# A two-layer interaction tower: first tile reordered and loaded in parts, and one layer-0 product laid out as two half-height products

## What was changed

- Layer 0 takes six full products with 124 rows (117, and 7 spare rows that hold further pairs of fields) and a rest, `LEFT`. The rest's pairs (32 fields by 2 shifts) fill 64 partitions; its first 512 columns lie in partitions 0 to 63 and its second 512 in 64 to 127. VectorE forms it in one 128x512 multiply, and TensorE takes it in two matmuls of 64 rows each, into two banks. The six products keep their shape but for the rows. Each half loads four more blocks for the rest and three of 7 rows.
- Layer 0 has an accumulator of its own for each half.
- Tile 0 is gathered and transposed in two batches (32 fields, 7 fields), and its x loads are split in an early and a late part.
- Layer 1 of (0,0) runs directly behind layer 0 of (0,0); layer 0 of (0,1) follows and then layer 0 of (1,0). Its x copies lie in rooms of `t_tiles` and `feat_a` that are still free. Tile 1 is transposed later in layer 1 of (0,0), and staged behind all of that layer's high parts.

```diff
-SHIFT_BASE_STEP = [(9, 1), (24, 1), (18, 2), (24, 3), (4, 3)]
+SHIFT_BASE_STEP = [(0, 1), (3, 1), (6, 1), (0, 0), (17, 0)]
 NX = len(SHIFT_BASE_STEP)
-X_ORDER = (0, 2, 1, 3, 4)
-XROWS = max(b + s * (GROUPS - 1) for b, s in SHIFT_BASE_STEP) + F
+X_ORDER = (3, 0, 1, 2, 4)
+LEFT = (NX, NX)
+LEFT_SHIFTS = (18, 19)
+LEFT_ROWS = 32
+HALF = P // NBANK
...
+SPARE = F - LEFT_ROWS
+SPARE_FROM = {0: LEFT_ROWS, 3: (LEFT_ROWS + LEFT_SHIFTS[0]) % F, 4: (LEFT_ROWS + LEFT_SHIFTS[1]) % F}
+SPARE_PAIRS = ((0, 3), (0, 4))
+ROWS0 = P0 + SPARE
...
+BATCHES = ((0, PIECES - 1), (PIECES - 1, PIECES))
+FIELDS_IN = [(lo * P // D, min(hi * P // D, F)) for lo, hi in BATCHES]
+EARLY_ROWS = {j: FIELDS_IN[0][1] - base - step * (GROUPS - 1) for j, (base, step) in enumerate(SHIFT_BASE_STEP)}
...
-UNITS0 = [[(0, 2)], [(0, 3), (1, 3), (2, 3)], [(0, 4), (1, 4), (2, 4)]]
+UNITS0 = [[LEFT], [(0, 3), (1, 3), (2, 3)], [(0, 4), (1, 4), (2, 4)]]
...
+        spare_head, spare_right = t_tiles[:, 1], feat_a[:, 0:COLS]
+        spare_lefts = feat_a[:, COLS:2 * COLS].rearrange("p (a c) -> p a c", c=BANK)
...
-        ps_x = ps("ps_x", [P, HALVES * COLS])
-        ps_0 = ps("ps_0", [P, COLS])
+        ps_x = ps("ps_x", [P, COLS])
+        ps_0 = [ps(f"ps_0{h}", [P, COLS]) for h in range(HALVES)]
         ps_1 = ps("ps_1", [P, COLS])
...
+        def left_view(i, h, side, q):
+            rows = x_dram[i]
+            shift, apart = ((0, 0), (LEFT_SHIFTS[0], LEFT_SHIFTS[1] - LEFT_SHIFTS[0]))[side]
+            return bass.AP(rows.tensor, rows.offset + shift * (D * P) + h * COLS + q * BANK,
+                           [[D * P, LEFT_ROWS], [apart * D * P, len(LEFT_SHIFTS)], [1, BANK]])
...
+            def load_first_x():
+                def left(side):
+                    for q in range(NBANK):
+                        sp.dma_start(left_tiles[q * HALF:(q + 1) * HALF, side, :], left_view(0, 0, side, q))\
+                            .then_inc(first_left, 16)
+                def spares(j):
+                    sp.dma_start(head_tiles[P0:ROWS0, j, :], spare_view(0, 0, j)).then_inc(first_x[j], 16)
+                def part(j, begin, end):
+                    sp.dma_start(x_tiles[begin * GROUPS:end * GROUPS, j, :], x_part_view(j, begin, end))\
+                        .then_inc(first_x[j], 16)
+                sp.wait_ge(first_written[0], 32)
+                left(0)
+                for j in X_ORDER:
+                    part(j, 0, EARLY_ROWS[j])
+                for j in EARLY_SPARES:
+                    spares(j)
+                sp.wait_ge(first_written[1], 16)
+                left(1)
+                for j in X_ORDER:
+                    part(j, EARLY_ROWS[j], F)
+                    if j in SPARE_FROM and j not in EARLY_SPARES:
+                        spares(j)
...
+                for side, q, view in lefts:
+                    sp.dma_start(left_tiles[q * HALF:(q + 1) * HALF, side, :], view).then_inc(left_loaded, 16)
                 for j in X_ORDER:
                     sp.dma_start(x_tiles[:, j, :], views[j]).then_inc(x_loaded[j], 16)
-            def load_s(i, h, done=None, turn=None):
+                    if j in SPARE_FROM:
+                        sp.dma_start(head_tiles[P0:ROWS0, j, :], spares[j]).then_inc(x_loaded[j], 16)
...
-            write_x(0)
-            load_x(0, 0)
-            load_s(0, 0)
-            load_x(0, 1, C0.units)
-            write_y(0, 0)
+            write_first_x()
+            load_first_x()
+            load_first_s(S_FREE[0][0])
             load_t(0, 0)
-            write_y(0, 1)
+            load_first_s(S_FREE[1][0])
+            load_second_x()
+            load_second_s(*S_FREE[0])
+            write_x(1)
+            load_x(1, 0, FIRST_L1.units)
+            load_second_s(*S_FREE[1])
             load_t(0, 1)
-            def tile(i, first=False):
+            load_x(1, 1, L1_ODD.units)
+            write_y(1, 0)
+            load_t(1, 0)
+            load_s(1, 0, 0, L1_ODD)
...
+            def left_part(acc, slot, first):
+                weights = w0_sb[:, PLAIN0.index(LEFT), :]
+                for q in range(NBANK):
+                    rows = slice(q * HALF, (q + 1) * HALF)
+                    mm = nc.tensor.matmul(acc[:, q * BANK:(q + 1) * BANK], weights[rows], unit_ring[rows, slot, 0, :],
+                                          start=first, stop=False)
+                mm.then_inc(plains_used, 1)
...
+            for n in range(len(BATCHES)):
+                transpose_first(n, emb[0])
...
-            layer0_odd(0)
-            layer1_even(0, hook=lambda: next_x(1, 1, 16 * F))
+            layer1_even(0, FIRST_L1, hook=lambda: next_x(1, 1, 16 * F), hook_at=2)
+            layer0_odd(0, FIRST_L0_ODD)
             layer0_even(0)
             layer1_odd(0)
-            with pe.Fori(0, (TILES - EMBS) // EMBS) as turn:
+            layer0_odd(1)
...
+            highs1(0, FIRST_L1, slice(None))
+            act.wait_ge(first_written[0], 32)
+            act.wait_ge(first_written[1], 16)
+            stage_x(1)
+            evacuate1(0, FIRST_L1, 0)
+            evacuate0(0, FIRST_L0_ODD, 0, 1, write=True)
+            highs1(0, L1_ODD, slice(0, AHEAD))
+            evacuate0(0, L0_EVEN, 1, 0)
+            move_sums0(0)
+            highs1(0, L1_ODD, slice(AHEAD, None))
+            evacuate1(0, L1_ODD, 1)
...
+            def form_left(slot, lefts):
+                nc.vector.tensor_tensor(unit_ring[:, slot, 0, :], lefts[:, 0, :], lefts[:, 1, :],
+                                        ALU.mult).then_inc(units_formed, 1)
...
-            layer0(0, L0_ODD, 0, 1, previous=STEPS0)
-            layer1(0, L1_EVEN, 0, sums_of(None, 0), previous=STEPS0 + STEPS0)
-            layer0(0, L0_EVEN, 1, 0)
-            layer1(0, L1_ODD, 1, joins_of(0))
+            layer1(0, FIRST_L1, 0, previous=STEPS0)
+            layer0(0, FIRST_L0_ODD, 0, 1)
+            layer0(0, L0_EVEN, 1, 0, previous=STEPS1 + STEPS0)
+            layer1(0, L1_ODD, 1, ((lambda: sum0(0),), (), (lambda: join_sums0(0),)), STEPS0 + STEPS0, reduce_at=0)
```

More of the change, by code:

```diff
@@ L255, in interaction_kernel @@
         gathered = [sem(f"gathered{n}") for n in range(EMBS)]
+        first_gathered = [sem(f"first_gathered{n}") for n in range(len(BATCHES))]
+        first_transposed = sem("first_transposed")
+        first_staged = sem("first_staged")
+        first_written = [sem(f"first_written{n}") for n in range(len(BATCHES))]
+        first_x = [sem(f"first_x{j}") for j in range(NX)]
+        first_left = sem("first_left")
+        second_x = [sem(f"second_x{j}") for j in range(NX)]
+        second_left = sem("second_left")
         gather_begun = sem("gather_begun")
@@ L311, in x_view, with x_part_view, spare_view @@
                            [[D * P, F], [step * D * P, GROUPS], [1, COLS]])
+        def x_part_view(j, begin, end):
+            base, step = SHIFT_BASE_STEP[j]
+            rows = x_dram[0]
+            return bass.AP(rows.tensor, rows.offset + (base + begin) * (D * P),
+                           [[D * P, end - begin], [step * D * P, GROUPS], [1, COLS]])
+        def spare_view(i, h, j):
+            rows = x_dram[i]
+            return bass.AP(rows.tensor, rows.offset + SPARE_FROM[j] * (D * P) + h * COLS,
+                           [[D * P, SPARE], [1, COLS]])
+        def left_view(i, h, side, q):
+            rows = x_dram[i]
+            shift, apart = ((0, 0), (LEFT_SHIFTS[0], LEFT_SHIFTS[1] - LEFT_SHIFTS[0]))[side]
+            return bass.AP(rows.tensor, rows.offset + shift * (D * P) + h * COLS + q * BANK,
+                           [[D * P, LEFT_ROWS], [apart * D * P, len(LEFT_SHIFTS)], [1, BANK]])
         def s_view(i, h, k):
@@ L342, in write_x, with write_first_x, to @@
                 sp.dma_start(again, x_stage[:, 0:AGAIN, :]).then_inc(x_written, 16)
-            def load_x(i, h, last_use=None):
-                written = i * (16 * X_WRITES) + 16 * X_WRITES
+            def write_first_x():
+                def to(line, count):
+                    return x_dram[0, line:line + count * P].rearrange("(t p) b -> p t b", p=P)
+                sp.wait_ge(first_staged, 1)
+                sp.dma_start(to(0, PIECES - 1), x_stage[:, 0:PIECES - 1, :]).then_inc(first_written[0], 16)
+                sp.dma_start(to(XD, AGAIN), x_stage[:, 0:AGAIN, :]).then_inc(first_written[0], 16)
@@ new lines, in load_second_x @@
+            def load_second_x():
+                for q in range(NBANK):
+                    for side in range(2):
+                        sp.dma_start(spare_lefts[q * HALF:(q + 1) * HALF, side, :], left_view(0, 1, side, q))\
+                            .then_inc(second_left, 16)
+                for j in X_ORDER:
+                    tile = spare_right if j == NX - 1 else spare_head[:, j, :]
+                    sp.dma_start(tile[0:P0, :], x_view(0, 1, j)).then_inc(second_x[j], 16)
+                    if j in SPARE_FROM:
+                        sp.dma_start(tile[P0:ROWS0, :], spare_view(0, 1, j)).then_inc(second_x[j], 16)
```

(149 more changed lines are left out.)

81 lines of the change are left out of this document (54 added, 27 removed).

## What the kernel has to compute

```python
def _cin_layer(h, h0, W, b):
    z = jnp.einsum('bhd,bmd->bhmd', h, h0)
    z = z.reshape(z.shape[0], -1, z.shape[-1])
    y = jnp.einsum('oc,bcd->bod', W, z) + b[None, :, None]
    return jax.nn.relu(y)
e = jnp.stack([tbl_0[ids[:, 0]], ..., tbl_38[ids[:, 38]]], axis=1)   # 2048 x 39 x 16
y0 = _cin_layer(e, e, W0, b0)                                         # 128 outputs
direct1 = _cin_layer(y0[:, :64], e, W1, b1)                           # 128 outputs
z = jnp.sum(jnp.concatenate([y0[:, 64:], direct1], axis=1), axis=-1)
h = jnp.concatenate([z, dense_ctx], axis=1)
h = jnp.maximum(h @ W_top1 + b_top1, 0.0)
h = jnp.maximum(h @ W_top2 + b_top2, 0.0)
return h @ W_top3
```

## Baseline

| | before |
|---|---|
| time, median of 3 runs | 1537.43 us (1536.2 to 1538.57) |
| time of the profiled execution | 1536.87 us |
| its span in the profile | 1534.9 us |
| TensorE busy (matmul) | 1445.9 us, 94% |
| VectorE busy | 1409.7 us, 92% |
| ScalarE busy | 546.1 us, 36% |
| GpSimd busy | 1035.8 us, 67% |
| moved by DMA | 254.53 MB, mean 166 GB/s |

### Its profile

How to read it: one execution, slowest core, us unless ns; L and a number is a source line. 1 busy time by engine, 2 the same in 40 slices (tenths; PEclk the granted TensorE clock), 3 DMA queues, 4 the chain that set the end, 5 groups by cost and what they waited for, 6 DMA issues and landing times.

```text
span 1534.9 us, 14836 instructions
## 1 busy us (share of the span) xinstructions
PE 1445.9 (94%) x4384; PEld 818.7 (53%) x4384; DVE 1409.7 (92%) x1006; ACT 546.1 (36%) x452; POOL 1035.8 (67%) x643
## 2 busy tenths in 40 slices
PE   0189999999999999999999999999999999999999
PEld 0035555555555555555555555555555555555557
DVE  1068999999999999999999999999999999999972
ACT  0022434334333343334233343333233333343346
POOL 7788888888888886798888888885988860000000
PEclk9989999999999999999999999999999999999999
DMA  2478877777777877667768877676667776564500
GB/s 68 107 182 208 196 184 183 184 176 181 184 169 185 195 184 180 176 172 178 183 171 193 191 185 185 157 185 189 173 171 197 183 182 187 161 178 117 151 0 1
DMA packets 105999, 254.53 MB, mean 166 GB/s; under 512 B 19169, under 2 KB 47697, under 8 KB 105962
## 3 DMA queue, kind: packets, MB, share of 16 engines
q1 hardware_dynamic: 85530, 248.83, 62.6%
q0 software_dynamic: 20448, 5.45, 4.5%
HBM read 236.50 MB, written 17.70 MB: 166 GB/s over the span
## 4 chain that ended last, share of the span: by engine, by line
DVE 44%; PE 26%; issue 20%; DMA 5%; POOL 2%; DVEq 1%; SPq 1%; ACT 0%; POOLq 0%; ACTq 0%
DVE unit_ring L778 31%; PE ps L449 16%; DVE low_ring L817 11%; PE ps L459 7%; DMA s_tiles<-x_rows 3%; POOL emb L418 2%; DVE feat_a L862 2%; DMA x_tiles<-x_rows 2%; DVE direct_sums L855 1%; DMA y_rows<-hidden 1%; PE ps L557 0%; PE ps L559 0%; PE ps L558 0%; DVEq L796 0%; PE ps_x L559 0%
## 5 line engine op out<-in xcount | busy, mean ns | idle before, releaser
L418 POOL DMA_INDIRECT emb<-in_tbl,ids_ring x624 | 1026.6, 1645 | 190.1 <-issue 190.1
L449 PE MATMUL ps<-unit_ring,w_sb 128*128 128x512 f32 (+1 forms) x2176 | 986.4, 597 | 27.4 <-DVE unit_ring L778 25.2
L778 DVE TENSOR_TENSOR unit_ring<-s_tiles,t_tiles 128x1024 f32<-128x1024 f32 (+1 forms) x512 | 740.2, 1489 | 0.9 <-DMA s_tiles<-x_rows 0.2
L449 PEld LDWEIGHTS ps<-unit_ring,w_sb 128*128 128x128 f32 (+1 forms) x2176 | 411.7, 191 | 457.6 <-issue 413.2
L637 ACT ACTIVATE high_ring<-unit_ring 128x1536 fp32r<-128x1536 f32 (+1 forms) x256 | 323.8, 1271 | 554.0 <-DVE unit_ring L778 549.3
L817 DVE TENSOR_TENSOR low_ring<-unit_ring,high_ring 128x1536 fp32r<-128x1536 f32 (+1 forms) x256 | 381.4, 1490 | 6.3 <-ACT high_ring L637 6.3
L459 PE MATMUL ps<-high_ring,w_high 128*128 128x512 f32 x640 | 353.7, 553 | 3.6 <-DVE low_ring L817 3.6
L778 DVE TENSOR_TENSOR unit_ring<-x_tiles 117x1536 f32<-117x1536 f32 (+1 forms) x160 | 253.0, 1650 | 70.3 <-DMA x_tiles<-x_rows 70.3
L459 PE MATMUL ps<-low_ring,w_high 128*128 128x512 f32 x640 | 251.9, 394 | 0.0
L459 PE MATMUL ps<-high_ring,w_low 128*128 128x512 f32 x640 | 249.2, 389 | 0.0
L459 PEld LDWEIGHTS ps<-high_ring,w_high 128*128 128x128 f32 x640 | 120.6, 188 | 82.1 <-issue 57.2
(11 more groups left out here) (39 smaller groups left out, 196.8 us busy)
## 6 DMA issues: line engine op xcount, KB each, us to landing
s_tiles<-x_rows SPq DMA_DIRECT2D x160, 512.0 KB, 9.8
x_tiles<-x_rows SPq DMA_DIRECT2D x160, 468.0 KB
t_tiles<-y_rows SPq DMA_DIRECT2D x128, 512.0 KB, 8.1
emb<-in_tbl,ids_ring POOLq DMA_INDIRECT x624
x_rows<-x_stage SPq DMA_DIRECT2D x32, 256.0 KB, 2.4
y_rows<-hidden SPq DMA_DIRECT2D x32, 256.0 KB, 6.7
x_tiles<-in_wt SPq DMA_DIRECT2D x2, 512.0 KB, 7.5
x_rows<-x_stage SPq DMA_DIRECT2D x16, 56.0 KB, 2.0
```

The lines of the kernel that those rows point to most:

```text
L418: nc.gpsimd.indirect_dma_start(out=emb[i % EMBS][:, f * D:(f + 1) * D], out_offset=None, in_=tables[f], in_offset=bass.IndirectOffsetOnAxi ...
L449: mm = nc.tensor.matmul(acc[:, q * BANK:(q + 1) * BANK], weights[:, order.index(pair), :], unit_ring[0:rows, slot, n * len(banks) + at, :] ...
L778: nc.vector.tensor_tensor(out[:, 0:len(unit) * len(banks), :], operand(left, [a for a, _ in unit]), operand(right, [b for _, b in unit]), ...
```

## Expected

TensorE and VectorE were both taken as full, so both had to be relieved. From 1537.4 us, 10 (8 to 12 over 15.4 tiles) and 3 at the beginning come off: about 1524 us, range 1513 to 1536.

## On the chip

The kernel needs nearly the same time, 0.46% more.

With the whole change the kernel takes 1543.83 us (median of 7, 1542.31 to 1544.81) against 1537.47 us (7 runs, 1536.2 to 1538.57): a ratio of 1.0046, 95% interval 1.0036 to 1.0055. It is slower by about 6.4 us. The forecast was 1524 us.

The account below looks back on a forecast made before the run.

Parts of the forecast that it names:

- Two full engines, both relieved, so that a tile gets shorter: Full stretch, 86.69 us a tile: shorter only if TensorE and VectorE are both relieved; VectorE saves 1.07 us, floor about 85.6.
- How far the two 64-row matmuls overlap: TensorE, layer 0's rest: partial overlap saves one 0.43 us pass a half, less some loss: 0.5 to 0.8 us a tile.
- The beginning: Before layer 0 of (1,0), at 143.17 us: earlier parts and layer 1 could gain 10 us; late tile 1 leaves 3.
- The strongest way to the other side: Half-height matmuls run in sequence with losses, tile 1's late loads eat the early start: about 1540 us; slower overall 0.08.

## Review

### Why the prediction was wrong

The main cause: the change shortens every tile in the full part of the kernel by 1.07 us, about 14 us over its 13 tiles, but loses about 22 us before that part begins. That leaves 8 us in the profiled executions; by the medians the kernel takes 1543.83 us against 1537.47. Most of the loss has two sources: the additional blocks that the new layout loads, and the later staging of tile 2. The mark used below is VectorE's sum over tile 0, which comes at 213.24 us before and at 226.02 us after.

- **Two full engines, both relieved, so that a tile gets shorter: right.** A tile went from 86.69 to 85.62 us, VectorE's saving of 1.07 us to the hundredth. With the new layer-0 layout put alone into the old kernel (1533.06 us) the tiles are just as short, so that part owes nothing to the order or the second accumulator.
- **How far the two 64-row matmuls overlap: right in kind, a little small.** I expected them to save one pass of 0.43 us a half, less some loss at the changes of height: 0.5 to 0.8 us a tile. The four passes of the two matmuls take 1.06 us and not 1.72, and the changes of height take back about 0.1 us on either side, which leaves TensorE about 0.45 us a half, 0.9 us a tile. The tile gained 1.07 us; where the small rest comes from was not traced. So the full part brought 14 to 15 us, not 8 to 12. The Trainium skill, TensorE: Matmul & The Clock Gate, section "The mechanism", says that weight loads overlap with matmuls in flight only where the row group differs. The trace does not bear out the "only": two loads of full height are over 0.30 us after the first begins, while the second of their passes starts 0.53 us after the first, so by these records the second load, too, ran beside a pass of full height.
- **The beginning, counted as a gain of 3 us from the split loads and the earlier layer 1: the step that failed.** It was a loss of 12.8 us at the sum over tile 0, and of 8.8 us more (95.48 us against 86.67) in the next tile. Three things were missed or mis-sized:
  1. *The extra blocks have no term in the sum.* Four of 128 KB and three of 28 KB (7 rows of 1024 numbers) are 596 KB more for a half, a quarter on top of 5 x 468 KB. In full tiles that is hidden; at the beginning VectorE stands and waits for x and s. The old kernel with these blocks loaded and not used took 1545.91 us against 1536.17, with the sum over tile 0 10.4 us late and tiles of 86.68 us. The layout alone had that sum 12.05 us late; what the other 1.6 us are was not tried, nor what the blocks cost within the new order.
  2. *Tile 2 was overlooked.* I saw that tile 1 is staged late, but the change also transposes and stages tile 2 later, and the single queue of loads then holds y, t and s of tile 1 behind x of tile 2. VectorE then waits 9.77 us for s. With tile 2 staged as later tiles are, the whole change takes 1533.15 us and that wait is gone.
  3. *The earlier layer 1 brings nothing net.* It begins at 97.38 us (103.41 before), but with one half of layer 0 less done, behind a wait of 16.69 us for t, where layer 0 of (0,1) used to be worked, and VectorE later waits 9.85 us for x of (1,0). With tile 2 staged as later tiles are, the whole change takes 1533.15 us; the layout alone in the old order takes 1533.06 us. Splitting the loads does bring layer 0 forward by 5 to 7 us against the same kernel with all of them issued at the end, which takes 1550.9 us in one execution; the rest of the new order uses that up.
- **The strongest way to the other side (half-height matmuls one behind the other with a loss at each change of height, and late loads of tile 1: about 1540 us) was near in time and half right in cause**: the loads were late, through tile 2 and the additional bytes more than through tile 1, but the half-height matmuls do overlap. The nearness of the number is in part luck.

Open: with tiles 1 and 2 both staged earlier the kernel takes 1530.58 us, 5.6 us under before, where 15 us (14 tiles from that sum on) were to be had; the sum over tile 0 is still 8.4 us late (221.67 against 213.24). How much of that staging tile 1 earlier brings is not shown: with tile 1 alone staged earlier (1541.03 us) VectorE's wait for x falls from 9.85 to 3.63 us, but VectorE then waits 5.19 us for a high part that ScalarE, which now stages tile 1 first, delivers late. A lighter first load was not tried.

### What to carry to other kernels

A layout that trades engine time for more bytes is paid for where the engine waits for bytes: price it once for the full stretches, by the engines, and once for the beginning, by the load that ends the first wait. When a step is moved later, follow every wait on it into the queues that are taken in order, and see what stands behind it that doesn't need it, also one tile further on. A reordering that starts a later stage sooner must say what fills the wait which the moved work used to fill.

### What the runs showed of the hardware

- Two f32 matmuls of 64 rows each, in the upper and lower half of the array and into two banks, start their passes in pairs and take 1.06 us for 512 columns each, where two of full height take 1.72 us (four passes of 0.43 us). The pass ahead of them and the first pass of full height behind them take about 0.1 us more each, so about 1.27 us stand against 1.72: 1.4 times as fast.
- After a write of 56 KB, issued by ScalarE at 58.13 us, the loads on SP's queue that wait for it follow 7.2 us later where early loads are still under way (0.75 MB of them move in that time), and 1.8 us later without them. The Trainium skill, DMA: Bandwidth & Descriptors, section "Issuing engines are not separate DMA queues", says that DMAs started by the scalar, sync or gpsimd engine run on the same 16 DMA engines and interleave. The trace agrees: 0.75 MB of SP's loads and 0.06 MB of ScalarE's write move in the same 7.2 us.
